# Part products of the score stacks in another order, with six loads per half image instead of eight

## The chip, the cores and the metric

The kernel runs on 8 cores of one Trainium2 chip, four images of 256 x 256 on each core, without traffic between cores. The metric is the device time in microseconds of the slowest core.

## The reference

Each image goes through a Haar wavelet transform with gated bands, then an attention block with 16 heads of 16 dimensions over 256 tokens, then a feed-forward block. The change touches the attention's scores alone:

```python
k = (x @ Wk).reshape(b, t, h, s).transpose(0, 2, 1, 3)
q = (x @ Wq).reshape(b, t, h, s).transpose(0, 2, 1, 3)
dot = jnp.einsum('bhqd,bhkd->bhqk', q * scale, k * scale)
attn = jax.nn.softmax(dot, axis=-1)
```

## The kernel before

Queries and keys (float32) are split into three bfloat16 parts: high, middle and low. A score is the sum of six part products (query part, key part), so six blocks of 16 rows are stacked on 96 partitions of `qs` and `ks`, and one matmul sums all of them. The blocks are made by a trip through DRAM: the parts of a half image (8 heads) are stored in two transfers, the four planes that are not low first (`high_to_dram`), the two low planes once they are subtracted (`low_to_dram`). In DRAM the six planes lie in the order key low, key middle, key high, query high, query middle, query low. `stacks_in` then loads runs of neighbouring planes onto the partitions of the stacks, all from the queue of the sync engine, first those that need no low part. TensorE makes the scores twice: as pieces (`piece`), of which VectorE takes the row maxima, and a slot later transposed (`scores`), for the exponential. `piece` waits for all loads of its half image by counting `STACK_LOADS` of them; slots overlap four images.

Of the kernel before, what the change touches and what calls it, by code (L numbers as in the profile page):

```python
# [24 lines left out]
D = E // H  # L25
# [16 lines left out]


PARTS = 3
Q_PARTS = (0, 1, 0, 1, 0, 2)
K_PARTS = (2, 1, 1, 0, 0, 0)
assert sorted(zip(Q_PARTS, K_PARTS)) == [(q, k) for q in range(PARTS) for k in range(PARTS - q)]
KS = len(Q_PARTS) * D
KM = KS + 2
# [8 lines left out]
CLIP = QB - FFN_EPS  # L58
ROUND = 1.5 * 2.0 ** 23
FIRST_SLOT = -4  # L60
STACK_LOADS = 8
LAST_ORDER = (2, 0, 3, 1)
WARM = 7
WARM_TO_IMAGE = 5
# [3 lines left out]
def build(nc, x, gate_w, gate_b, attn_w, ffn_w, rows, out):  # L68
# [4 lines left out]
    with ctx:  # L73
# [201 lines left out]
        def run(slot):  # L275
            for s in range(FIRST_SLOT, NI):
                slot(Slot(s))
# [31 lines left out]
        def max_rows(eng, i, half):  # L309

            eng.wait_ge(mlo_ok, 2 * i + half + 1)
            for part in range(2):
                eng.dma_start(qs[i % 2][KS + part:KS + part + 1, half * HC:(half + 1) * HC],
                              mT[:, i % 2, half, part]).then_inc(mrow_in[i % 2], 16)
# [3 lines left out]
        @block.sync  # L318
        def _(sp):
            sp.dma_start(img[0][:], x[0]).then_inc(x_in[0], 16)  # L320
            sp.dma_start(gw[:, GW_SIZE[0]:], gate_w[:, GW_SIZE[0]:]).then_inc(gates_in, 16)
            sp.dma_start(gw[:, 0:GW_SIZE[0]], gate_w[:, 0:GW_SIZE[0]]).then_inc(gates0_in, 16)
            sp.dma_start(gbias[:], gate_b).then_inc(gbias_in, 16)
            sp.dma_start(img[1][:], x[1]).then_inc(x_in[1], 16)
            sp.dma_start(w_attn[:].rearrange("p n c e -> p (n c e)"), attn_w).then_inc(attn_w_in, 16)
            sp.dma_start(w_ffn[:].rearrange("p n c e -> p (n c e)"), ffn_w).then_inc(ffn_w_in, 16)
            sp.dma_start(w_rows[:].rearrange("p n e -> p (n e)"), rows).then_inc(ffn_w_in, 16)
            sp.wait_ge(made_dve, 1)
            for b in range(2):
                sp.dma_start(ks[b][KS:KM].rearrange("p h t -> p (h t)"), ones_b[:]).then_inc(key_ones_in, 16)  # L330

            def tokens_in(g):

                sp.wait_ge(rec_ok, g + 1)
                if g == 0:
                    sp.wait_ge(rec_pool, 1)
                for i in range(GI):
                    for b in range(CB):
                        first = (i * CB + b) * (IP // CB)
                        sp.dma_start(h1[:, g * GI + i, :, b * CW:(b + 1) * CW],  # L340
                                     img[g][first:first + IP // CB].rearrange("p (r c e) -> p r c e", c=QC, e=CW)
                                     ).then_inc(h1_in[g * GI + i], 16)

            def high_to_dram(i, f):
                to, from_ = parts_dram[i, f].rearrange("a p t -> p a t"), parts[:, i % 2, f]
                sp.wait_ge(mid_ok, 2 * i + f + 1)
                sp.dma_start(to[:, NOT_LOW], from_[:, NOT_LOW]).then_inc(high_out[i % 2][f], 16)

            def low_to_dram(i, f):
                to, from_ = parts_dram[i, f].rearrange("a p t -> p a t"), parts[:, i % 2, f]  # L350
                sp.wait_ge(low_ok, 2 * i + f + 1)
                sp.dma_start(to[:, LOW], from_[:, LOW]).then_inc(low_out[i % 2][f], 16)

            def stacks_in(i, f):

                b = i % 2
                src = parts_dram[i, f, 0]
                part, head = P * T, HC * T
                q_to, k_to = (stack[:, f * HC:(f + 1) * HC].rearrange("p h t -> p (h t)") for stack in (qs[b], ks[b]))

                def load(to, first, size):

                    sp.dma_start(to, bass.AP(tensor=src.tensor, offset=src.offset + first * part,  # L363
                                             ap=[[head, size * D], [1, head]])).then_inc(stack_in[b][f], 16)

                sp.wait_ge(high_out[b][f], 16 * (i // 2 + 1))
                if i >= 2:
                    sp.wait_ge(sc_ps, H * (i - 2) + HC * (f + 1))
                load(q_to[0:2 * D], 3, 2)
                load(q_to[2 * D:4 * D], 3, 2)  # L370
                load(k_to[4 * D:5 * D], 2, 1)
                load(k_to[5 * D:KS], 2, 1)
                sp.wait_ge(low_out[b][f], 16 * (i // 2 + 1))
                load(q_to[4 * D:5 * D], 3, 1)
                load(q_to[5 * D:KS], 5, 1)
                load(k_to[0:2 * D], 0, 2)
                load(k_to[2 * D:4 * D], 1, 2)

            def slot(t):
                if t.s == FIRST_SLOT:  # L380
                    tokens_in(0)
                if t.s > 0:
                    max_rows(sp, t.img(0), 1)
                if t.s >= 0 and t.has(2):
                    stacks_in(t.img(2), 0)
                if t.s > 0 and t.has(1):
                    max_rows(sp, t.img(1), 0)

                if t.has(3):
                    high_to_dram(t.img(3), 0)  # L390
                    low_to_dram(t.img(3), 0)
                    if t.has(0):
                        stacks_in(t.img(2), 1)
                    high_to_dram(t.img(3), 1)
                    if t.s < -1:
                        stacks_in(t.img(3), 0)
                    low_to_dram(t.img(3), 1)
                    if t.s < -1:
                        stacks_in(t.img(3), 1)
                    if t.s == FIRST_SLOT + 1:  # L400
                        tokens_in(1)
                elif t.s > 0 and t.has(2):
                    stacks_in(t.img(2), 1)

            run(slot)
            for n, i in enumerate(LAST_ORDER):
                sp.wait_ge(y_ok, n + 1)
                sp.dma_start(out_v[i], oy[i]).then_inc(out_done, 16)
            sp.wait_ge(out_done, 16 * NI)
# [560 lines left out]
        def _(pe):  # L970
# [37 lines left out]
            def piece(i, n):  # L1008
                pair, c = divmod(n, QC)
                if n % HC == 0:  # L1010
                    pe.wait_ge(stack_in[i % 2][n // HC], 16 * STACK_LOADS * (i // 2 + 1))
                g = H * i + n
# [309 lines left out]
```

## Time and profile before

| | before |
|---|---|
| time, median of 2 runs (lowest to highest) | 153.93 us (153.54 to 154.31) |
| profiled execution: its time | 153.26 us |
| profiled execution: span of the slowest core (of all cores) | 151.5 us (150.1 to 151.5) |
| busy PE / DVE / ACT / POOL | 75% / 75% / 44% / 33% |
| the chain that ended last: PE / DVE / DMA / SPq (sync engine's queue) | 52% / 19% / 7% / 3% |
| DMA | 15.86 MB, mean 105 GB/s |

PE is TensorE, DVE VectorE, ACT ScalarE, POOL GpSimd, SP the sync engine, which issues nearly all transfers. The chain that ended last is followed back from the last instruction, at each step to what released it; an engine's share of the chain, not its busy share, says what time it set. Start-up (images in, wavelets, gates) takes about the first 32 us of the span, the projection of the first image and its stacks the time to about 50 us, and from there the attention of the images follows.

### The profile page before, as it was taken

Reading aid. Unit: us, or ns where it says so; the run is one execution under the profiler, and the core shown is the slowest. Engines: PE = TensorE matmul, PEld = TensorE weight load, DVE = VectorE, ACT = ScalarE, POOL = GpSimd, SP = SyncE. Lnnn points to the kernel's source line nnn. Section 1 sums busy time; section 2 is a strip of 40 time slices with the busy share of each in tenths; the row PEclk is TensorE's granted clock in tenths of the full one; section 3 lists DMA queues with packets and bytes.
Section 4 is the critical chain, followed back from the end, with each engine's and each line's share of the span. In section 5 each row is a group of like instructions: output and inputs, shape, how many; then the busy total and the mean of one; then the engine's idle time right before and its main releaser. Section 6 shows DMA issues by size and latency. Waiting matters only on the chain.

```text
span 151.5 us, 2610 instructions; the slowest of 8 cores (150.1 to 151.5 us)
## 1 busy us (share of the span) xinstructions
PE 113.3 (75%) x882; PEld 80.4 (53%) x882; DVE 114.0 (75%) x298; ACT 66.5 (44%) x142; POOL 49.8 (33%) x67
## 2 busy tenths in 40 slices
PE   0000103969895896899998998999899798999891
PEld 0000103767683684676684675556666365667780
DVE  1589699768799699799668779868995551187893
ACT  3002050003613221276779757566483866632260
POOL 2526929964963305041613400001060106022000
PEclk9999999999999599999999999999999999999999
DMA  4999300600375897791565555033000000000007
GB/s 121 244 272 317 128 0 0 139 0 0 103 169 143 194 227 202 190 229 50 127 189 161 137 170 165 5 103 107 0 6 1 1 8 0 0 0 0 2 8 273
DMA packets 13394, 15.86 MB, mean 105 GB/s; under 512 B 2116, under 2 KB 10436, under 8 KB 13252
## 3 DMA queue, kind: packets, MB, share of 16 engines
q1 hardware_dynamic: 13284, 15.67, 38.2%
q8 instruction: 7, 0.11, 0.3%
q14 instruction: 7, 0.06, 0.1%
q10 hardware_dynamic: 96, 0.02, 0.1%
HBM read 10.34 MB, written 4.19 MB: 96 GB/s over the span
## 4 chain that ended last, share of the span: by engine, by line
PE 52%; DVE 19%; DMA 7%; POOL 7%; ACT 5%; issue 5%; SPq 3%; DVEq 0%; ACTq 0%; POOLq 0%
PE ps_o L1044 9%; PE ps_s L1029 8%; PE ps_m L1016 7%; DVE negm L812 5%; DVE prob L660 4%; PE ps_b L988 4%; PE ps_a L981 4%; PE ps_m L1146 4%; DMA img<-x 3%; SPq L363 3%; PE ps_a L974 3%; PE ps_b L981 2%; DMA parts_scratch<-parts 2%; DMA ks<-parts_scratch 2%; ACT parts L506 2%
## 5 line engine op out<-in xcount | busy, mean ns | idle before, releaser
L812 DVE TENSOR_REDUCE negm<-ps_m 128x2 f32<-128x512 f32 x64 | 41.3, 682 | 11.3 <-PE ps_m L1016 11.1
L577 ACT ACTIVATE prob<-ps_s 128x512 f32<-128x512 f32 x64 | 36.8, 599 | 18.4 <-PE ps_s L1029 17.9
L1016 PE MATMUL ps_m<-ks,qs 96*128 96x256 bf16 x128 | 25.2, 284 | 1.9 <-DMA ks<-parts_scratch 1.6
L1029 PE MATMUL ps_s<-qs,ks 98*128 98x256 bf16 x128 | 24.1, 274 | 1.6 <-ACT prob L577 1.4
L1068 PE MATMUL ps_s<-w_attn,ident 128*128 128x256 f32 x42 | 12.3, 441 | 9.2 <-DVE img L307 9.2
L1044 PE MATMUL ps_o<-prob,vaug 128*32 128x256 f32 x256 | 17.1, 385 | 0.0
L1029 PEld LDWEIGHTS ps_s<-qs,ks 98*128 98x128 bf16 x128 | 10.5, 97 | 10.5 <-ACT prob L577 6.7
L449 POOL TENSOR_TENSOR parts<-res,parts 128x512 bf16<-128x512 f32 x7 | 8.4, 1201 | 21.8 <-ACT parts L506 21.8
L1016 PEld LDWEIGHTS ps_m<-ks,qs 96*128 96x128 bf16 x128 | 12.5, 101 | 5.4 <-DMA ks<-parts_scratch 2.3
L1068 PEld LDWEIGHTS ps_s<-w_attn,ident 128*128 128x128 f32 x42 | 9.0, 225 | 10.7 <-issue 9.3
L469 POOL TENSOR_SCALAR rs<-mv 128x2 f32<-128x2 f32 x4 | 0.8, 193 | 37.9 <-DVE mv L849 37.9
L1064 PE MATMUL ps_o<-gpart,blk 128*128 128x10 f32 x4 | 1.0, 314 | 16.4 <-DVE gpart L660 16.4
L1044 PEld LDWEIGHTS ps_o<-prob,vaug 128*32 128x32 f32 x256 | 6.7, 109 | 6.2 <-issue 3.3
L506 ACT ACTIVATE xnT<-ps_a 128x512 f32<-128x512 f32 x4 | 2.4, 596 | 16.7 <-PE ps_a L974 16.7
L1064 PEld LDWEIGHTS ps_o<-gpart,blk 128*128 128x128 f32 x4 | 0.8, 250 | 16.8 <-issue 15.2
L660 DVE CUSTOM_DVE_ANT_0 prob<-coef,gw 128x48 f32<-128x48 f32 (+3 forms) x19 | 9.5, 561 | 0.1
L981 PE MATMUL ps_a<-xnT,w_attn 128*128 128x256 f32 x32 | 8.3, 391 | 1.2 <-ACT xnT L506 1.2
L981 PE MATMUL ps_b<-xnT,w_attn 128*128 128x256 f32 x32 | 8.1, 385 | 0.3 <-DVE mT L817 0.3
L506 ACT ACTIVATE parts<-res 128x512 bf16<-128x512 f32 x8 | 5.0, 624 | 6.0 <-DVE res L796 6.0
L981 PEld LDWEIGHTS ps_a<-xnT,w_attn 128*128 128x128 f32 x32 | 5.6, 189 | 2.8 <-ACT xnT L506 2.2
L506 ACT ACTIVATE oT<-ps_o 128x256 f32<-128x256 f32 x16 | 6.1, 379 | 1.9 <-PE ps_o L1044 1.9
L981 PEld LDWEIGHTS ps_b<-xnT,w_attn 128*128 128x128 f32 x32 | 5.7, 190 | 1.2 <-DVE mT L817 0.6
(150 smaller groups left out, 212.1 us busy)
## 6 DMA issues: line engine op xcount, KB each, us to landing
parts_scratch<-parts SPq DMA_DIRECT2D x8, 256.0 KB, 3.0
qs<-parts_scratch SPq DMA_DIRECT2D x16, 128.0 KB, 2.9
ks<-parts_scratch SPq DMA_DIRECT2D x16, 128.0 KB, 2.8
gw<-gate_w SPq DMA_DIRECT2D x1, 1152.0 KB, 9.5
img<-x SPq DMA_DIRECT2D x2, 512.0 KB, 8.4
h<-img SPq DMA_DIRECT2D x8, 128.0 KB, 2.8
parts_scratch<-parts SPq DMA_DIRECT2D x8, 128.0 KB, 2.4
ks<-parts_scratch SPq DMA_DIRECT2D x16, 64.0 KB, 2.9
```

The lines of the kernel that those rows point to most:

```text
L449: pool.tensor_tensor(parts[:, i % 2, f, LOW], res[:, f], parts[:, i % 2, f, MIDDLE], ALU.subtract).then_inc(low_ok, 1)
L506: return act.activation(to, from_, ACT.Copy, scale=scale)
L577: act.activation(flat(prob[:, h % 8]), ps_s[h % 2][:], ACT.Exp, scale=SCALE).then_inc(exp_ok, 1)
L660: done = dve.tensor_tensor_reduce(out=junk[:, start:start + size], in0=data, in1=gw[:, start:start + size], scale=1.0, scalar=0.0, op0=ALU ...
L812: dve.tensor_reduce(negm[:, i % 2, half, c, 2 * j:2 * j + 2], scores, AX.X, ALU.max, negate=True).then_inc(max_ok, 1)
L981: last = pe.matmul(ps[:, side * T:(side + 1) * T], (wk, wq)[side][:, e, f * P:(f + 1) * P], xnT[:, i % 2, e], start=(e == 0), stop=(e == E ...
L988: last = pe.matmul(ps[:, c * E:(c + 1) * E], tileT[:, e, c * P:(c + 1) * P], w[:, e], start=(e == 0), stop=(e == EC - 1))
L1016: last = pe.matmul(ps_m[g % 3][:, j * T:(j + 1) * T], qs[i % 2][0:KS, 2 * pair + j, c * P:(c + 1) * P], ks[i % 2][0:KS, 2 * pair + j], sta ...
L1029: last = pe.matmul(ps_s[h % 2][:, c * T:(c + 1) * T], ks[i % 2][0:KM, h, c * P:(c + 1) * P], qs[i % 2][0:KM, h], start=True, stop=True)
L1044: last = pe.matmul(ps_o[j * 2 * D:(j + 1) * 2 * D, 0:T], vaug[:, i, c, 4 * quad + j], prob[:, (4 * quad + j) % 8, c], start=(c == 0), stop ...
L1068: pe.matmul(ps_s[0][:, 0:E], ident[:], w_attn[:, 0, 0], start=True, stop=True)
L1146: pe.matmul(ps_y[i][:, c * E:(c + 1) * E], zT[:, i, e, c * P:(c + 1) * P], wf[:, e], start=(e == 0 and c == 0), stop=False)
```

## The change

The six part products stand in another order on the partitions of the stacks. The first three blocks of the queries' stack are now query high, middle, low, and the first three of the keys' stack key low, middle, high, which are three neighbouring planes in DRAM each. The last three blocks need no low part. Each half image is loaded with six transfers (128, 128, 64 and 64 KB behind the stores of the high and middle parts, 192 and 192 KB behind those of the low parts) where there were eight (128, 128, 64, 64 and 64, 64, 128, 128 KB).

```diff
-Q_PARTS = (0, 1, 0, 1, 0, 2)
-K_PARTS = (2, 1, 1, 0, 0, 0)
+Q_PARTS = (0, 1, 2, 0, 1, 0)
+K_PARTS = (2, 1, 0, 1, 0, 0)
...
-STACK_LOADS = 8
+STACK_LOADS = 6
...
                 sp.wait_ge(high_out[b][f], 16 * (i // 2 + 1))
                 if i >= 2:
                     sp.wait_ge(sc_ps, H * (i - 2) + HC * (f + 1))
-                load(q_to[0:2 * D], 3, 2)
-                load(q_to[2 * D:4 * D], 3, 2)
-                load(k_to[4 * D:5 * D], 2, 1)
+                load(q_to[3 * D:5 * D], 3, 2)
+                load(k_to[3 * D:5 * D], 1, 2)
+                load(q_to[5 * D:KS], 3, 1)
                 load(k_to[5 * D:KS], 2, 1)
                 sp.wait_ge(low_out[b][f], 16 * (i // 2 + 1))
-                load(q_to[4 * D:5 * D], 3, 1)
-                load(q_to[5 * D:KS], 5, 1)
-                load(k_to[0:2 * D], 0, 2)
-                load(k_to[2 * D:4 * D], 1, 2)
+                load(q_to[0:3 * D], 3, 3)
+                load(k_to[0:3 * D], 0, 3)
```

## Rows read from the trace of the kernel before

**Rows 1.** The chain of waits about the first image's scores: start us, us, what

```profile
44.54 1.99 SPq L363
46.58 0.42 SPq L363
47.04 2.63 DMA ks<-parts_scratch
49.71 1.46 PE ps_m L1016 x6
...
52.92 2.48 DVE negm L812 x4
```

**Rows 2.** Waits of TensorE: engine line waited for: us, times, longest

```profile
PE ps_m L1016 <- DMA ks<-parts_scratch: 1.6, 2, 1.2
```

**Rows 3.** DMA issues of the page: KB each, median us from issue to landing

```profile
parts_scratch<-parts SPq DMA_DIRECT2D x8, 256.0 KB, 3.0
ks<-parts_scratch SPq DMA_DIRECT2D x16, 128.0 KB, 2.8
```

## Prediction

> The change acts where a stack of attention operands is brought back from DRAM. After the start-up only the first image's scores are held by that: over the whole span TensorE's piece matmuls waited for stack loads twice, 1.6 us together [rows 2], and the chain of waits runs through the sync engine's issues just before them [rows 1]. Later images have their stacks early; there the chain goes over TensorE and VectorE, so nothing is to be had.
>
> Each half image loses two of its eight issues, at 0.42 us apiece [rows 1], 0.84 us in all. The bytes are equal, 768 KB. The six start with the same 384 KB behind the high parts, and then two loads of 192 KB stand where four stood behind the low parts. Landing hardly depends on size (128 KB took 2.8 us, 256 KB 3.0 us [rows 3]), so I add 0.1 us for the larger last load: the first piece should start at about 48.95 instead of 49.71 us. The second half gains both halves' issues, up to 1.7 us, but there VectorE's maxima, 2.48 us for four [rows 1], set the pace, so it adds nothing. The one issue of 1.99 us [rows 1], 1.57 us over the others, has no releaser in the trace; I leave it in, as the last issue. Without it the gain would be about 2.3 us.
>
> Of the 0.75 us some is lost in the waits between engines further on; I count 0.6 us.
>
> The strongest way to the slower side: two 192 KB loads in 0.84 us are faster than the queue takes them, and the long issue comes once more in each of the first image's halves and in the tail of its landing, 2 x 1.57 us, which gives about 157 us.
>
> I predict 153.3 us, no change by the 2% bound, with a range of 151.9 to 154.4 us; the chances are 0.06 for faster by over 2%, 0.91 for within 2% and 0.03 for slower by over 2%.

## The result and the profile after

The change made the kernel slower, by less than the 2% bound.

| | before | after |
|---|---|---|
| time, median (lowest to highest) | 153.99 us (153.28 to 154.50, 12 runs) | 155.39 us (154.06 to 156.13, 13 runs) |
| ratio to before, 95% interval | | 1.0088 (1.0059 to 1.0117) |
| profiled execution: its time | 153.26 us | 155.30 us |
| profiled execution: span, slowest core (all cores) | 151.5 us (150.1 to 151.5) | 153.5 us (150.1 to 153.5) |
| chain that ended last: PE / DVE / DMA / SPq | 52% / 19% / 7% / 3% | 51% / 17% / 14% / 2% |

Some executions, of the kernel before too, ran with one die's cores at a lower granted clock and took up to 168 us; the ratios and the counts of cores below leave such executions out (of the kernel turned by 32 partitions only two are left), the medians of times do not.

The DMA share of the chain doubled. The page's list of DMA issues after the change tells which transfers grew (KB each, median us from issue to landing); it answers to [rows 3]:

```profile
parts_scratch<-parts SPq DMA_DIRECT2D x8, 256.0 KB, 3.2
qs<-parts_scratch SPq DMA_DIRECT2D x8, 192.0 KB, 3.6
ks<-parts_scratch SPq DMA_DIRECT2D x8, 192.0 KB, 4.1
```

The last load of a half image, on which everything waits, takes 4.1 us, where 128 KB took 2.8 us and a store of 256 KB takes 3.2 us. Size alone doesn't explain it: the larger transfer is the faster one, though as a store it goes the other way.

The chain of waits after the change (core 7, the slowest; start us, us, what) answers to [rows 1]:

```profile
44.13 0.42 SPq L363
44.55 0.04 issue
44.59 5.56 DMA ks<-parts_scratch
50.16 0.05 issue
50.20 1.46 PE ps_m L1014 x6
```

The issues do go faster. The last load of the first half left at 44.59 us, where it had left at 47.04 us on the slowest core before: 2.45 us gained. But it was under way for 5.56 us in place of 2.63 us, 2.93 us lost, and so the first piece started at 50.20 us and not at 49.71 us. These are the slowest cores of each run. The median over all eight cores, worked out from the issues and landings in the two traces, says the same: from the issue of the first load to the landing of the last, the first half image took 6.76 us before and 7.81 us after; the first piece started at 48.83 and 49.85 us; and the span is 150.92 and 152.10 us. The 1.0 us lost there is close to the 1.2 us at the end, but the experiments below show that the first half alone doesn't set the end: with eight loads in the new order the first piece started 0.45 us later than before (49.28 us), and the median span was 1.6 us longer (152.55 us).

TensorE's waits for stacks answer to [rows 2]; core 7's row and then core 1's (us, times, longest):

```profile
PE ps_m L1014 <- DMA ks<-parts_scratch: 1.7, 1, 1.7
```
```profile
PE ps_m L1014 <- DMA ks<-parts_scratch: 2.4, 2, 1.8
```

A wait of 1.7 us looks little against the 1.6 us of before. A row of waits counts only the idle time just ahead of the instruction; it does not say that all work behind it has moved. The chain and the starting times say that.

The late landing is not only the first image's. On core 1 the chain goes through the load of image 1's first half, before the change (first fence) as after it (second):

```profile
59.35 3.23 DMA ks<-parts_scratch
```
```profile
59.86 4.85 DMA ks<-parts_scratch
```

Before the change the chains of five of the eight cores (1, 4, 5, 6 and 7) pass through that load. The median of its landing is 63.29 us, and image 1's first piece starts at 63.34 us: that stack came just in time. After the change it lands at 64.27 us, and the piece starts at 64.49 us.

And it is not crowding by other transfers alone. Around the last half image, when little else is on the queue, DMA issues after the change in the stretch from 98 to 108 us of core 7 (columns as above) still read:

```profile
qs<-parts_scratch SPq DMA_DIRECT2D x1, 192.0 KB, 3.7
ks<-parts_scratch SPq DMA_DIRECT2D x1, 192.0 KB, 4.1
```

### The profile page after: what moved, and what is told of

Same layout as the page of the kernel before. It is cut to its first block, busy times and chain, and to the rows that moved or that the text cites. A ratio compares the mean times of both kernels' runs of the same rounds, so it can differ in the third digit from the quotient of the medians.

```text
span 153.5 us, 2594 instructions; the slowest of 8 cores (150.1 to 153.5 us)
## 1 busy us (share of the span) xinstructions
PE 114.6 (75%) x882; PEld 81.4 (53%) x882; DVE 114.3 (74%) x298; ACT 66.5 (43%) x142; POOL 50.5 (33%) x67
## 4 chain that ended last, share of the span: by engine, by line
PE 51%; DVE 17%; DMA 14%; ACT 5%; issue 5%; POOL 4%; SPq 2%; ACTq 1%; DVEq 0%; POOLq 0%
PE ps_o L1042 9%; PE ps_s L1027 8%; PE ps_m L1014 7%; DVE prob L658 4%; PE ps_b L986 4%; DVE negm L810 4%; DMA ks<-parts_scratch 4%; PE ps_m L1144 4%; DMA qs<-mT 3%; DMA img<-x 3%; PE ps_a L979 2%; PE ps_b L979 2%; PE ps_a L972 2%; DMA parts_scratch<-parts 2%; DMA h<-img 2%
## 5 line engine op out<-in xcount | busy, mean ns | idle before, releaser
L1014 PE MATMUL ps_m<-ks,qs 96*128 96x256 bf16 x128 | 25.9, 290 | 1.7 <-DMA ks<-parts_scratch 1.7
L1014 PEld LDWEIGHTS ps_m<-ks,qs 96*128 96x128 bf16 x128 | 13.1, 103 | 4.7 <-DMA ks<-parts_scratch 2.1
L504 ACT ACTIVATE mT<-ps_b 8x256 bf16<-8x256 f32 x8 | 2.9, 366 | 9.5 <-PE ps_b L1003 9.5
```

Source lines behind the costliest of these rows:

```text
L504: return act.activation(to, from_, ACT.Copy, scale=scale)
L1014: last = pe.matmul(ps_m[g % 3][:, j * T:(j + 1) * T], qs[i % 2][0:KS, 2 * pair + j, c * P:(c + 1) * P], ks[i % 2][0:KS, 2 * pair + j], sta ...
```

## Experiments

Two theories are left to tell apart. Theory A: it matters which partitions the two loads behind the low parts write. Theory B: these loads are larger and follow each other faster than the four they replaced. In the kernel before, those 384 KB went to partitions 64 to 95 of `qs` and 0 to 63 of `ks`; in the changed kernel both loads write partitions 0 to 47. All experiments compute the same scores, with the blocks of the contraction at other places.

### Both large loads on different partitions

The edit to the changed kernel:

```diff
-Q_PARTS = (0, 1, 2, 0, 1, 0)
-K_PARTS = (2, 1, 0, 1, 0, 0)
+Q_PARTS = (0, 0, 1, 0, 1, 2)
+K_PARTS = (2, 1, 0, 0, 1, 0)
...
-                load(q_to[3 * D:5 * D], 3, 2)
-                load(k_to[3 * D:5 * D], 1, 2)
-                load(q_to[5 * D:KS], 3, 1)
-                load(k_to[5 * D:KS], 2, 1)
+                load(q_to[D:3 * D], 3, 2)
+                load(k_to[4 * D:KS], 1, 2)
+                load(q_to[0:D], 3, 1)
+                load(k_to[3 * D:4 * D], 2, 1)
...
-                load(q_to[0:3 * D], 3, 3)
+                load(q_to[3 * D:KS], 3, 3)
```

> The six loads keep their number, sizes, DRAM sources and issue order, with the two 192 KB loads last; only the partitions differ: the queries' large load writes partitions 48 to 95 and the keys' 0 to 47, where in the changed kernel both write 0 to 47. Theory A, that the two last loads land late because they write the same 48 partitions one right after the other: their medians from issue to landing fall from 3.6 and 4.1 us to about 3.1 us, and the time from 155.4 to between 153.0 and 154.2 us. Theory B, that six loads put more bytes on the queue in less time and a load of 192 KB takes longer for its size: 3.6 and 4.1 us stay, and so does 155.4 us.

Measured: 153.66 us, 0.9964 of the kernel before (0.9928 to 1.0001), so not clearly faster than before. DMA issues of the page:

```profile
qs<-parts_scratch SPq DMA_DIRECT2D x8, 192.0 KB, 3.1
ks<-parts_scratch SPq DMA_DIRECT2D x8, 192.0 KB, 3.7
```

With the same six issues, sizes and sources the slowdown is gone. Theory B falls as the main cause. The landings hit for the queries and miss for the keys: 3.7 us and not 3.1. That load still writes 0 to 47.

### The changed order with eight loads

```diff
-STACK_LOADS = 6
+STACK_LOADS = 8
...
-                load(q_to[0:3 * D], 3, 3)
-                load(k_to[0:3 * D], 0, 3)
+                load(q_to[0:2 * D], 3, 2)
+                load(q_to[2 * D:3 * D], 5, 1)
+                load(k_to[0:2 * D], 0, 2)
+                load(k_to[2 * D:3 * D], 2, 1)
```

> The order of the part products and the partitions of the changed kernel, but each 192 KB load split into one of 128 and one of 64 KB, so eight issues per half image again. Theory A: the 384 KB behind the low parts still go to partitions 0 to 47 alone, so the last load still lands late, over 3.4 us after its issue though it has only 64 KB (2.9 us for 64 KB of keys in the kernel before), and the time is 155 to 156.3 us. Theory B: eight issues at 0.42 us and loads of at most 128 KB bring back the landing of 2.7 to 2.9 us and the 154.0 us of the kernel before.

Measured: 155.21 us, 1.0089 of the kernel before (1.0044 to 1.0134). All rows of stack loads in its DMA issues:

```profile
qs<-parts_scratch SPq DMA_DIRECT2D x16, 128.0 KB, 2.9
ks<-parts_scratch SPq DMA_DIRECT2D x16, 128.0 KB, 3.1
...
qs<-parts_scratch SPq DMA_DIRECT2D x16, 64.0 KB, 3.1
ks<-parts_scratch SPq DMA_DIRECT2D x16, 64.0 KB, 3.1
```

The time is as expected under theory A, and the whole slowdown is there with eight loads of at most 128 KB: neither six issues nor loads of 192 KB are needed for it. The landing of the single load is not as expected: 3.1 us for the last 64 KB, not over 3.4. The delay is spread over four loads here. Over the whole half it shows: 7.07 us from the first issue to the last landing where the kernel before took 6.76 us with as many issues (medians over cores, first half). That is 0.3 us; how 0.3 us there become 1.4 us at the end was not followed through the trace.

### The changed kernel turned by 48 partitions

```diff
-Q_PARTS = (0, 1, 2, 0, 1, 0)
-K_PARTS = (2, 1, 0, 1, 0, 0)
+Q_PARTS = (0, 1, 0, 0, 1, 2)
+K_PARTS = (1, 0, 0, 2, 1, 0)
...
-                load(q_to[3 * D:5 * D], 3, 2)
-                load(k_to[3 * D:5 * D], 1, 2)
-                load(q_to[5 * D:KS], 3, 1)
-                load(k_to[5 * D:KS], 2, 1)
+                load(q_to[0:2 * D], 3, 2)
+                load(k_to[0:2 * D], 1, 2)
+                load(q_to[2 * D:3 * D], 3, 1)
+                load(k_to[2 * D:3 * D], 2, 1)
...
-                load(q_to[0:3 * D], 3, 3)
-                load(k_to[0:3 * D], 0, 3)
+                load(q_to[3 * D:KS], 3, 3)
+                load(k_to[3 * D:KS], 0, 3)
```

> The changed kernel with its six blocks turned by 48 partitions: same pairs, same loads, same order, but both 192 KB loads write 48 to 95 and the four loads behind the high parts 0 to 47. Theory A in the form that it is about which partitions are written: the two 192 KB loads land in 3.0 to 3.4 us instead of 3.6 and 4.1, the four loads ahead of them land later than their 2.9 to 3.6 us, and the time lies between, 153.8 to 155.0 us. Theory A in the form that any two large loads to the same partitions of the two stacks hold each other up: 3.6 and 4.1 us stay, 155.4 us. Theory B: nothing changes, 155.4 us. By the Trainium skill, page SBUF — State Buffer, section Door 1: The DMA port swizzle, partitions 0 to 47 lie behind 8 of 16 DMA ports and 48 to 95 behind 12, which is the first form.

Measured: 153.20 us, 0.993 of the kernel before (0.990 to 0.996).

```profile
qs<-parts_scratch SPq DMA_DIRECT2D x8, 192.0 KB, 3.4
ks<-parts_scratch SPq DMA_DIRECT2D x8, 192.0 KB, 3.8
```

The time is below the expected 153.8 to 155.0 us; the landings hit for the queries (3.4 us) and miss for the keys (3.8 us, expected up to 3.4). Nothing differs from the changed kernel but the partitions, and 2 us come back. The two loads write the same 48 partitions here as well, so that alone is not what holds them up. The loads ahead of them now crowd 0 to 47, and they are no faster; but the half as a whole lands sooner.

### Turned by 16, and by 32

The same turn, so that the two large loads write 16 to 63 (all below 64) or 32 to 79. Turned by 16:

```diff
-Q_PARTS = (0, 1, 2, 0, 1, 0)
-K_PARTS = (2, 1, 0, 1, 0, 0)
+Q_PARTS = (0, 0, 1, 2, 0, 1)
+K_PARTS = (0, 2, 1, 0, 1, 0)
...
-                load(q_to[3 * D:5 * D], 3, 2)
-                load(k_to[3 * D:5 * D], 1, 2)
-                load(q_to[5 * D:KS], 3, 1)
-                load(k_to[5 * D:KS], 2, 1)
+                load(q_to[4 * D:KS], 3, 2)
+                load(k_to[4 * D:KS], 1, 2)
+                load(q_to[0:D], 3, 1)
+                load(k_to[0:D], 2, 1)
...
-                load(q_to[0:3 * D], 3, 3)
-                load(k_to[0:3 * D], 0, 3)
+                load(q_to[D:4 * D], 3, 3)
+                load(k_to[D:4 * D], 0, 3)
```

> The changed kernel turned by 16 partitions, so that both 192 KB loads write 16 to 63: all below 64, as in the changed kernel, but mostly other partitions than there. Theory A, first form (the half of the stacks below partition 64 takes data at a limited rate, whichever of its partitions are written): 3.6 and 4.1 us to landing as in the changed kernel, and a time of 154.9 to 156.0 us. Theory D, that partitions 0 to 15 are the slow ones, or that any other place than the changed kernel's helps: 3.1 to 3.4 and 3.7 to 3.8 us, and a time of 153.2 to 154.3 us, as with the turn by 48.

Measured: 155.20 us, 1.0068 of the kernel before (1.0039 to 1.0098). Its two large loads:

```profile
qs<-parts_scratch SPq DMA_DIRECT2D x8, 192.0 KB, 3.7
ks<-parts_scratch SPq DMA_DIRECT2D x8, 192.0 KB, 4.3
```

Turned by 32:

```diff
-Q_PARTS = (0, 1, 2, 0, 1, 0)
-K_PARTS = (2, 1, 0, 1, 0, 0)
+Q_PARTS = (0, 1, 0, 1, 2, 0)
+K_PARTS = (1, 0, 2, 1, 0, 0)
...
-                load(q_to[3 * D:5 * D], 3, 2)
-                load(k_to[3 * D:5 * D], 1, 2)
+                load(q_to[0:2 * D], 3, 2)
+                load(k_to[0:2 * D], 1, 2)
                 load(q_to[5 * D:KS], 3, 1)
                 load(k_to[5 * D:KS], 2, 1)
...
-                load(q_to[0:3 * D], 3, 3)
-                load(k_to[0:3 * D], 0, 3)
+                load(q_to[2 * D:5 * D], 3, 3)
+                load(k_to[2 * D:5 * D], 0, 3)
```

> The changed kernel turned by 32 partitions, so that both 192 KB loads write 32 to 79, a third of each above 64. Theory A, first form: with that third taken off the lower half the two loads land in 3.1 to 3.4 and 3.7 to 3.9 us, and the time is 153.0 to 154.2 us. Theory D, in the form that it is about leaving partitions 0 to 15, gives the same here; that the share above 64 is what counts, in proportion (0 in the changed kernel with 155.4 us, two thirds after the turn by 48 with 153.2 us), gives about 154.3 us.

Measured: 153.02 and 153.56 us (two executions, so there is no interval); the kernel before had 153.98 us beside it. Its two large loads:

```profile
qs<-parts_scratch SPq DMA_DIRECT2D x8, 192.0 KB, 3.1
ks<-parts_scratch SPq DMA_DIRECT2D x8, 192.0 KB, 3.3
```

Theory D, that partitions 0 to 15 are the slow ones, falls with the turn by 16: the slow landing stays though the loads left partitions 0 to 15. It goes as soon as a third of each load lies above partition 64, and not in proportion to that third: the turn by 32 has the fastest large loads of all.

All in one table (half images by the median over cores, first issue to last landing, worked out from the traces):

| kernel | loads | partitions of the last loads, queries / keys | time or ratio | first half, us | image 1's first half, us |
|---|---|---|---|---|---|
| before | 8 | 64 to 95 / 0 to 63 | 1 | 6.76 | 6.38 |
| the change | 6 | 0 to 47 / 0 to 47 | 1.0088 | 7.81 | 6.89 |
| its order, eight loads | 8 | 0 to 47 / 0 to 47 | 1.0089 | 7.07 | 6.81 |
| turned by 16 | 6 | 16 to 63 / 16 to 63 | 1.0068 | 7.59 | 6.71 |
| large loads apart | 6 | 48 to 95 / 0 to 47 | 0.9964 | 6.67 | 6.51 |
| turned by 48 | 6 | 48 to 95 / 48 to 95 | 0.9930 | 6.50 | 6.27 |
| turned by 32 | 6 | 32 to 79 / 32 to 79 | 153.02, 153.56 us | 6.78 | 6.10 |

All that keep the last loads below partition 64 are slow; all that put part of them above it are not.

## Why the prediction was wrong

The prediction said 153.3 us, a gain of 0.6 us from two issues less per half image. The kernel took 155.4 us, 0.88% more than before.

The main cause of the slowdown is where the loads write, above all the last two of a half image, for which its first scores wait. The new order puts the queries' low part and the keys' low part into the first three blocks, so that the last two loads, 384 KB, both write partitions 0 to 47; the old order sent a third of those bytes to partitions 64 to 95. The last load then lands 4.1 us after its issue in place of 2.8 us for 128 KB; the same 192 KB landed in 3.3 to 3.8 us on the better placements. With the same six loads, but the blocks turned by 48 partitions so that the last two write 48 to 95, the kernel took 153.20 us, 0.993 of the time before. Turned by 16, which keeps both below partition 64 (16 to 63), it took 155.20 us, 1.007 of the time before. With the new order but eight loads again it took 155.21 us, so it is not the number of issues.

Point by point:

- "Two issues less, 0.84 us sooner" held, and more than held: by the median over cores the last load of the first half left at 44.34 us and not at 45.87 us. Besides the two issues, one long issue of 1.2 to 2.0 us stood ahead of that load on five of eight cores before and on none after.
- "Landing hardly depends on size, so 0.1 us for the larger last load" is the step that failed. Two numbers of the page, 128 KB in 2.8 us and 256 KB in 3.0 us, were taken for a law of size. The 256 KB are stores that read 128 partitions of `parts`; the loads write 48 of a stack. The term came out at 1.3 us in the page's median over half images (4.1 less 2.8 us). In the first half image, for which the sum was made, it was 2.85 us (5.54 less 2.69 us under way, medians over cores). Not all of that is placement: with the last loads on 48 to 95, on 32 to 79, or on 48 to 95 for the queries and 0 to 47 for the keys, the last load of the first half was still under way for 4.26 to 4.54 us. So in the first half about 1.6 to 1.9 us go with a larger load that leaves sooner after the others, and 1.0 to 1.3 us with the placement.
- "Later images have their stacks early" was wrong, and the rows to see it were in the trace before. The chain that was read belonged to core 2; on five of the other cores it passes through the load of image 1's first half, which landed at 63.29 us (median) for a piece that started at 63.34 us. After the change it landed at 64.27 us, and the piece started at 64.49 us.
- The rival on the slower side (bursts that the queue can't take, the long issue coming once more, 157 us) had the right direction and not the cause: each core had one long issue there before and after, and with the same bursts of six loads on other partitions the kernel was no slower than before.
- A gain of about the forecast size exists, but not where the prediction put it. Turned by 48 the six-load kernel gained 0.7%; with the queries' large load on 48 to 95 and the keys' on 0 to 47 it took 153.66 us against 154.16 us, a difference that the noise can hold. Yet in none of the three kernels with a good placement did the first piece start 0.75 us sooner: it started at 48.69 to 48.93 us, where the kernel before had 48.83 us, since the sooner issue was used up by the longer flight. What they gained shows from image 1 on, which the prediction had left out: its first half landed at 62.39 to 62.80 us, and not at 63.29 us. That the gain comes to about 0.6 us is luck. No run has the good placement with eight loads, so how much of it is due to six issues and how much to placement is not shown.

The Trainium skill, in SBUF — State Buffer, section "Door 1: The DMA port swizzle (why `[64,N]` ≈ `[32,N]`)", says that partitions 0 to 63 are reached through only 8 of the 16 DMA ports, the other 8 serving 64 to 127, at about 27 GB/s each. As an estimate from these figures of the Trainium skill, with the rows of the loads behind the low parts counted together, 0 to 47 of both stacks put sixteen rows of 4 KB on the busiest port, 64 KB or 2.4 us, and so does the turn by 16; the kernel before and the three good placements put eight there, 1.2 us. The traces agree in direction: the count sorts the seven kernels as their times do. In size they show less than the 1.2 us: the keys' 192 KB landed in 4.1 and 4.3 us with sixteen rows and in 3.3 to 3.8 us with eight. The turn by 16 tells this count from the idea that partitions 0 to 15 are slow: it left them and stayed slow.

What stays open is whether the two loads hold each other up, or each is slowed by its own placement alone. With the queries' large load on 48 to 95 and the keys' on 0 to 47, the keys' one took 3.7 us, between the 4.1 us with both on 0 to 47 and the 3.3 us with both on 32 to 79, which fits both. The placements that were fast again moved the loads ahead of the last two as well, so that it is the last two that matter rests on their landings and was not tested apart. Open too is the path from the later landing to the end of the kernel, part of which goes over TensorE's clock (below).

## What to carry to other kernels

When loads are merged or reordered, the destination belongs in the sum as much as the bytes and the issues: list which partitions each of the last loads writes, and try a placement that spreads those that everything waits for over both sides of partition 64. When loads of neighbouring planes are merged, turn the blocks so that the last loads are spread; here that alone made the difference between 0.9% slower and 0.7% faster. And read the chain on every core before calling a later stage early: the slowest core's chain did not show a wait that lay on the chains of five others.

## What the runs showed of the hardware

- The place in the partition range changed the landing of the same 192 KB from 3.3 us (32 to 79) to 4.3 us (16 to 63), with the same sources, order and issues.
- A later stack went with a lower clock of TensorE. In the profile after the change, the mean granted clocks of the cores (span, clock) are:

```profile
core 1: 152.3 us, clock 0.989
...
core 5: 153.0 us, clock 0.976
core 6: 152.9 us, clock 1.000
core 7: 153.5 us, clock 0.978
```

  Six of eight cores stand at 0.989 or lower, in the profile before the change one did, and in that of the kernel turned by 48 none. Stretches of core 7 (us, PE, PEld, DVE, ACT and POOL busy, granted clock, DMA share, GB/s) show when:

```profile
48.00:50.00 2.00, 0.51 (x3) 0.11 (x1) 1.00 (x3) 1.24 (x4) 1.60 (x2) 0.92 0.82 223
50.00:52.00 2.00, 1.80 (x9) 1.30 (x10) 1.15 (x2) 0.20 (x1) 0.89 (x1) 0.50 0.25 70
52.00:54.00 2.00, 2.00 (x11) 1.40 (x10) 1.92 (x4) 0.00 (x0) 0.00 (x0) 0.50 1.05 180
54.00:56.00 2.00, 2.00 (x12) 1.42 (x10) 1.51 (x4) 0.00 (x0) 0.00 (x0) 0.50 1.18 262
56.00:58.00 2.00, 2.00 (x24) 1.80 (x23) 1.97 (x6) 0.15 (x1) 0.23 (x1) 0.88 0.96 277
```

  TensorE was busy for 0.51 us of the 2 us in which it waited for the stack; then the clock was granted at 0.50 (1.2 GHz of 2.4) for three stretches, and 11 or 12 matmuls filled each of the last two, where 24 fill the next one at 0.88.
- The clocks on record for every execution say how often. A mean clock of 0.989 or lower had 42 of 112 cores with the changed kernel, 13 of 32 with the turn by 16 and 18 of 64 with the new order in eight loads, but 11 of 232 with the kernel before and 4 of 64 with the turn by 48 (14 of 80 and 4 of 16 with the other two good placements). With the changed kernel these cores took 152.6 us in the mean and the others 151.6 us, and one of them was the slowest core in 11 of 14 executions. With the turn by 16 the cores above 0.989 took 151.1 us, and such cores of the kernel before 151.2 us: there the slowdown sits on cores whose clock fell. This sorts cores after the fact; no run changes the clock alone, and core 6 above took 152.9 us at 1.000.
- The one issue of 1 to 2 us did not vanish with two issues less. Before, it was one of the last three loads of the first half on every core (1.16 to 1.99 us). After the change it is the store just behind the six loads on five cores (0.98 to 2.44 us), the sixth load itself on two (1.76 and 2.15 us) and the first load of the second half on one (1.13 us). On all eight cores of both traces a 16 KB packet of an instruction queue (`q8 instruction` in the page's list of DMA queues) is under way at that time: on core 2 before, from 44.52 to 46.18 us, with the long issue from 44.54 to 46.53 us. So it goes with the loading of instructions and not with the number of loads; that the one causes the other was not tested.
